# Second bf16 part of the feed-forward product: rounded by ScalarE instead of GpSimd

**Profile.** How to read it: one execution, slowest core, us unless ns; L and a number is a source line. 1 busy time by engine, 2 the same in 40 slices (tenths; PEclk the granted TensorE clock), 3 DMA queues, 4 the chain that set the end, 5 groups by cost and what they waited for, 6 DMA issues and landing times. The chain is left out here.

```text
span 4986.8 us, 59321 instructions
## 1 busy us (share of the span) xinstructions
PE 3605.3 (72%) x20608; PEld 2261.4 (45%) x20736; DVE 3099.4 (62%) x8314; ACT 1387.0 (28%) x3650; POOL 1633.8 (33%) x1494
## 2 busy tenths in 40 slices
PE   7788798858777789876777888884777778885000
PEld 3344687533333578633233377742333367752000
DVE  4734334148976765327977875507888776524788
ACT  2422333114412333212431333311441233321000
POOL 3120101015463431004555431102447342200776
PEclk9889788878788888787777888787879888887555
DMA  3211000125454331123446341121546442111888
GB/s 117 70 49 68 1 1 18 57 87 168 127 181 172 120 90 45 53 85 125 139 142 219 118 121 45 37 93 60 178 138 192 159 126 64 56 49 72 271 281 264
DMA packets 109269, 556.03 MB, mean 111 GB/s; under 512 B 22688, under 2 KB 23072, under 8 KB 101408
## 3 DMA queue, kind: packets, MB, share of 16 engines
q0 software_dynamic: 81920, 402.72, 26.3%
q1 hardware_dynamic: 20864, 143.08, 7.6%
q10 hardware_dynamic: 6176, 6.29, 0.4%
HBM read 542.32 MB, written 9.70 MB: 111 GB/s over the span
## 5 line engine op out<-in xcount | busy, mean ns | idle before, releaser
L1851 POOL DMA_INDIRECT ring<-experts_dram,idx x1024 | 1099.9, 1074 | 1420.3 <-DVE xr L1915 1013.6
L1915 DVE SCALAR_TENSOR_TENSOR xr<-ring,sum_w,xr 128x512 f32<-128x512 f32 x1024 | 821.1, 802 | 61.1 <-ACT sum_w L1876 53.2
L1887 DVE CUSTOM_DVE_ANT_0 ring<-ring,ht 128x256 f32<-128x256 f32 x1024 | 482.8, 472 | 94.6 <-DMA ring<-experts_dram,idx 89.2
L664 ACT ACTIVATE s_pre<-bank,s_ncs 128x128 f32<-128x128 f32 x1024 | 288.7, 372 | 274.8 <-PE bank L504 162.4
L1318 ACT COPY g_work<-bank 128x512 f32<-128x512 f32 x320 | 187.6, 586 | 489.9 <-PE bank L1248 320.5
L1513 DVE TENSOR_TENSOR g_work<-bank,level 128x512 f32<-128x512 f32 x256 | 174.2, 690 | 219.3 <-PE bank L1205 218.9
L1711 DVE MAX8 e_top<-bank 128x8 f32<-128x64 f32 x256 | 35.1, 216 | 425.2 <-PE bank L1659 425.2
L1205 PE MATMUL bank<-g_work 128*128 128x128 f32 x2048 | 295.7, 304 | 0.0
L1205 PEld LDWEIGHTS bank<-g_work 128*128 128x128 f32 x2048 | 276.2, 216 | 7.1 <-ACT g_work L1318 7.1
L1876 ACT ACTIVATE sum_w<-sum_zp 128x2 f32<-128x2 f32 x320 | 64.3, 201 | 582.7 <-DVE sum_zp L1894 582.3
L874 PE MATMUL bank<-slotC,f_f 128*128 128x512 bf16 x564 | 158.6, 437 | 79.2 <-POOL f_f L957 78.3
(11 more groups left out here) (331 smaller groups left out, 7682.2 us busy)
## 6 DMA issues: line engine op xcount, KB each, us to landing
ring<-experts_dram,idx POOLq DMA_INDIRECT x1024, 4.5
slotA<-w_xbc_dram SPq DMA_DIRECT2D x5, 2560.0 KB, 8.7
slotB<-w_z_dram SPq DMA_DIRECT2D x5, 2048.0 KB, 7.9
slotC<-w_o_dram SPq DMA_DIRECT2D x5, 2048.0 KB, 12.1
slotA<-w_qkv_dram SPq DMA_DIRECT2D x4, 2048.0 KB, 10.2
slotB<-w_qkv_dram SPq DMA_DIRECT2D x4, 2048.0 KB, 16.4
slotC<-w_z_dram SPq DMA_DIRECT2D x4, 2048.0 KB, 10.9
slotA<-w_o_dram SPq DMA_DIRECT2D x4, 2048.0 KB, 10.2
```

The costliest lines, as they stand in the source:

```text
L664: ins = A(lb[:, n % 2, j, :], o[:, j * P:(j + 1) * P], ACT.Exp, bias=ncs[:, t, h:h + 1])
L1851: self.nc.gpsimd.indirect_dma_start(out=self.s.rows[:, n % EBUF, i, :], out_offset=None, in_=self.d["experts"], in_offset=bass.IndirectOff ...
L1887: self.nc.vector.tensor_tensor_reduce(out=down, in0=down, in1=self.m.ht[:, t, :], scale=1.0, scalar=0.0, op0=ALU.mult, op1=ALU.add, accum_ ...
L1915: self.nc.vector.scalar_tensor_tensor(x, self.s.rows[:, n % EBUF, i, DP:], self.s.w[:, t, at:at + 1], x, ALU.mult, ALU.add).then_inc(self. ...
```

**Old kernel.**

- three runs: 4988.49 us median, 4986.02 to 4992.73
- profiled execution: 4988.54 us, span 4986.8 us, granted TensorE clock 0.804
- busy over the span: PE 72%, DVE 62%, POOL 33%, ACT 28%
- L929 product, L903 part one, L932 rest (stretch 3763 to 3866 us): DVE 745 ns, ACT 0.62 us, DVE 693 ns
- L955 part two, L957 part three (same stretch): POOL 754 ns and 1211 ns mean
- L1851 gather (same stretch): POOL 1091 ns mean x61, idle before them 18.2 us
- L1887 dot, L1915 add (whole span): DVE 472 ns and 802 ns mean
- L903 of two chunks in a row: starts at 3798.04 and 3808.13 us, so 10.09 us a chunk

**Reference program.**

```python
def _quantized_matmul(x, w, scale):
    wq = w.astype(jnp.float8_e4m3fn).astype(x.dtype)
    y = jnp.einsum('bsi,io->bso', x, wq)
    return y * scale
gate = jax.nn.silu(_quantized_matmul(x, gate_w, gate_scale))   # 512 -> 1536
up = _quantized_matmul(x, up_w, up_scale)
fuse = gate * up
return _quantized_matmul(fuse, down_w, down_scale)             # 1536 -> 512
...
# the experts of the sequence before, whose sum runs beside this block
de = down_embed[indices]
ue = up_embed[indices]
z = jnp.einsum('btd,bthkd->bthk', h, de)
z = act(z * jax.nn.softmax(sc, axis=-1))
out = jnp.einsum('bthk,bthkd->btd', z, ue)
```

**Modification.** After part one ScalarE waits for VectorE's subtraction and rounds part two too, ahead of the expert weights of that chunk. GpSimd waits for part two, and its own rounding is gone.

```diff
@@ block.scalar, first(c)
                     if c >= 2:
                         act.wait_ge(sem("f_d_mm"), c - 1)
                     nc.scalar.copy(fs[0][:, c % 2, :], f[:, c % 2, :]).then_inc(sem("f_f0"), 1)
+                    act.wait_ge(sem("f_fr"), c + 1)
+                    nc.scalar.copy(fs[1][:, c % 2, :], f[:, c % 2, :]).then_inc(sem("f_f1"), 1)
@@ block.gpsimd
                 for c in range(FF_T):
-                    pool.wait_ge(sem("f_fr"), c + 1)
+                    pool.wait_ge(sem("f_f1"), c + 1)
                     if c >= 2:
                         pool.wait_ge(sem("f_d_mm"), c - 1)
-                    g.tensor_copy(fs[1][:, c % 2, :], f[:, c % 2, :]).then_inc(sem("f_f1"), 1)
-                    pool.wait_ge(sem("f_f1"), c + 1)
                     g.tensor_tensor(fs[2][:, c % 2, :], f[:, c % 2, :], fs[1][:, c % 2, :], ALU.subtract).then_inc(sem("f_f"), 1)
                     if before:
                         before.pool(pool, FFN_STEPS[c])
```

**Estimate beforehand.** VectorE and GpSimd were taken to bound a 10.09 us chunk in sequences two to four. A 0.5 us stall cancels 0.5 us returned; about +3 us and 2 us given back sum close to zero: 4989 us, 4969 to 5001.

**Outcome.** About level: a run takes 0.31% more time than it did.

The changed kernel takes 5004.47 us (median of 20 runs, 4989.88 to 5021.37), the kernel before beside it 4988.31 us (20 runs, 4977.69 to 4997.45). The ratio is 1.0031 with a 95% interval of 1.0021 to 1.004: slower by 0.3%, or 16.2 us between the medians. The profiled execution after took 5021.37 us, the longest of its 20, so its span is not the size of the effect.

What follows compares the result with a forecast made beforehand.

Steps and rivals of the forecast that it cites:

- the late weight: ScalarE's weight behind subtraction and second rounding: there at about 3800.15, needed at 3799.65, so VectorE stalls about 0.5 us per chunk.
- no change as the likeliest case: Whole kernel: time within 0.2% of before, chance 0.50.
- sequence one would not move: Feed-forward stage of sequence one: no expert sum, TensorE sets the pace, nothing should change.
- GpSimd would run ahead and then wait for adds: GpSimd in each chunk: 0.7 us shorter, it runs ahead, then waits for adds or for part two.
- the freed dot: VectorE's dot beside GpSimd's removed rounding: 0.96 us against a mean of 0.47, so about 0.5 us return per chunk.
- the 0.88 us that part three costs an add: VectorE's add beside part three: 1.63 us there, 0.75 us alone; those 0.88 us stay.
- some 0.1 us: Part three may hold up the delayed add a little more, some 0.1 us; about +3 us over 36 chunks.
- The prediction's slow case: Part three always meets the delayed add in full: a chunk loses 0.3 us, 4999 us; slower had chance 0.23.
- the last chunks of the three stages: Last chunk of each of three stages: gives back up to 0.7 us, 2 us in all.

**Why the prediction was wrong: the late weight did not cancel against what VectorE got back.**

The prediction was 4989 us, 4969 to 5001, no change as the likeliest case. Measured were 5004.47 us, slower by 0.31%.

**The main cause.** The second rounding stands on ScalarE ahead of the chunk's first expert weight, so VectorE's first add, which needs that weight, starts 0.53 us late in every chunk beside an expert sum. Nothing made up for it: the 0.54 us that VectorE got back at the dot product that had run beside GpSimd's rounding went again into part three (GpSimd's subtraction), which now held an add for 1.57 instead of 0.88 us. The chunk went from 10.09 to 10.80 us. Two runs show what the late weight costs, from two sides. The kernel before, with ScalarE doing the extra rounding into a tile that nobody reads, took 5003.52 us and 10.80 us a chunk; there the first add also started 0.53 us late, and collisions cost VectorE only 0.16 us more than before. The changed kernel with only its first weight moved ahead of the second rounding took 4986.89 us, equal to before (ratio 0.9998, 0.9982 to 1.0015), and 10.21 us a chunk: the late weight costs 0.6 us a chunk, the whole of the loss.

**What was right.** That VectorE and GpSimd, not TensorE or ScalarE's busy time, set the pace of a chunk (in the kernel after it is VectorE, and GpSimd waits), and that sequence one would not move (118.32 and 118.26 us). The size of the late start: forecast about 0.5 us from the position of the weight behind subtraction and rounding, measured as 0.45 us of waiting, 0.53 us from start to start. The dot freed of GpSimd's rounding: from 0.96 to 0.42 us, as forecast. And that GpSimd would run ahead and then wait for adds.

**The step that failed.** The prediction let the late start and the freed dot cancel, took the 0.88 us that part three costs an add as fixed, and put "some 0.1 us" on a worse meeting of the delayed add with part three. In the kernel after the add lost 1.57 us to part three, so this term was 0.69 us per chunk and not 0.1. With it the sum is 0.53 - 0.54 + 0.69 + 0.06 (a third add that takes 0.80 instead of 0.74 us) = +0.74 us for a steady chunk, as measured (10.09 to 10.83 us). So the freed dot was no gain: before, VectorE lost 1.42 us per chunk to GpSimd's two instructions (0.54 and 0.88 us), after, 1.57 us to the one that was left. The prediction's slow case, part three meeting the delayed add in full, had the right mechanism at 0.3 us a chunk and 4999 us, so it was too small as well. Cutting part three to 8 of its 512 columns in the changed kernel took the add back to 0.75 us and the chunk to 9.26 us, which shows that the add is held by part three. The late weight is not what made part three dearer, or only for a small part: with the weight moved ahead it already cost 1.49 us, and with the late weight but GpSimd's rounding kept it cost 0.87 us. A smaller term missed too: the last chunks of the three stages were to give back up to 2 us, but from the start of the eleventh product to the end of the stage the three took 107.0 us together before and 106.6 us after.

**Where GpSimd's freed time went.** In the kernel after, part three holds the first add; behind it stand the second dot and the second add; GpSimd may issue the next gather only after that second add; and six gathers stand ahead of the next part three. GpSimd gave up 0.70 us of rounding and got 2.03 us of waiting for the add. Before, it had nearly none (1.7 us over some ten chunks, 19.4 us after). That this order ties GpSimd to VectorE, so that no slack takes up a delay, is read from the rows; no run took the wait away. The kernel before with GpSimd's rounding cut to 8 of 512 columns, and nothing given to ScalarE, took 4969.16 us (0.9963, 0.995 to 0.9977) and 9.68 us a chunk. By VectorE's account that gain of 17 us is the undisturbed dot (0.54 us) and not GpSimd's 0.70 us, as the short rounding still took 0.43 us and part three grew from 1.22 to 1.56 us. Where ScalarE does the rounding nothing of it is left, even with the weight ahead of it (4986.89 us, the time of before).

**Where the sum over the stage differs from 33 chunks.** 33 times 0.71 us (the difference of the medians) is 23.4 us, and the stages lost 17.3 us. The waits of VectorE for gathers in the three stages went from 21.7 to 17.4 us in these two profiles, which returns 4.3 us of the difference. The first chunk of each stage grew by only 0.12 us instead of 0.71 us, 1.8 us in all, which is the size of the rest; chunks that differ either way beyond that were not traced.

**The price of part three is not fixed.** It cost VectorE 0.88 us before, 0.87 us with ScalarE's extra rounding added, 0.95 us with GpSimd's rounding cut to 8 columns, 1.57 us after, and 1.49 us in the changed kernel with the weight moved ahead. The three lower prices are of kernels in which GpSimd still does a rounding just ahead of part three, the two higher ones of those in which it does none. No run shows why; whether it is the missing rounding on GpSimd or the wait for ScalarE's stays open. In every case the held instruction of VectorE ended 0.03 to 0.56 us after part three did. The page "SBUF — State Buffer" of the Trainium skill, in "Who interferes with whom", says that the ports VectorE and GpSimd share are an exclusive lock, and that a VectorE instruction with two inputs in SBUF contends with a GpSimd instruction that reads SBUF. The run without part three agrees, and so does a product of 128x2 that takes 0.16 us alone and 1.65 us beside part three. So the 0.88 us of one trace should not have been carried over.

**What to carry to other kernels.**

Before moving work onto an engine with idle time, look at what stands behind it in that engine's order and who waits for that: 28% busy did not make ScalarE free, since the 0.2 us weight behind the new instruction feeds the engine that sets the pace. Put the moved work behind such short hand-offs; here that order was worth the whole loss of 16 us, though no more than that. Where two engines hold each other up, give the length of a collision as a range and not as the figure of one trace: here it lay between 0.87 and 1.57 us beside an instruction of 1.17 to 1.56 us, so it can be longer than that instruction. And count the collisions of a chunk together: taking one of two away gave nothing back where the other grew.

**What the hardware showed that was not expected.**

- An add of VectorE that started 0.59 us before GpSimd's subtraction, by the records, and takes 0.75 us alone, was still held until 0.56 us after the subtraction's end (2.32 us). A product of 128x2 (0.16 us alone) that started 0.45 us before it took 1.65 us. So the recorded starts alone do not tell which of the two holds the other.
- It works the other way as well: GpSimd's subtraction took 1.56 us instead of 1.17 us when it started in the middle of an add, and VectorE then lost 0.95 us instead of about 1.5 us. GpSimd's rounding took 1.15 us instead of 0.62 us when it started just behind an add's start.
- A rounding of 8 columns on GpSimd took 0.43 us where one of 512 columns took 0.62 us.
- Adds beside gathers mostly took their 0.74 to 0.75 us; the gathers themselves took between 0.94 and 1.44 us in the chunks shown. The six of a chunk took 6.49 us before and 5.96 to 6.68 us in the other kernels.
